# Recommendation model on one Trainium2 core: feature vectors stored by category instead of by example

## The chip, the cores and the metric

The kernel runs on 1 core of one Trainium2 chip. The core has TensorE (PE, with its weight loads shown apart as PEld), VectorE (DVE), ScalarE (ACT), GpSimd (POOL) and SyncE (SP), which run side by side and meet only at semaphores. The metric is device time in microseconds (us) of one execution. Times per instruction are given in ns where they are small.

## The reference

The model is a DLRM: 2048 examples, 26 categories with an embedding row of 128 floats each, and 13 dense numbers that a small network turns into a 27th row of 128. The 27 rows of one example are multiplied with each other in pairs, and the pair products go through a top network.

```python
fm = emb_table[jnp.arange(N_CAT)[None, :], cat_idx]      # (2048, 26, 128)
h = relu(dense_x @ Wd1 + bd1); h = relu(h @ Wd2 + bd2)
dense = relu(h @ Wdf + bdf)                              # (2048, 128)
Z = jnp.concatenate([fm, dense[:, None, :]], axis=1)     # (2048, 27, 128)
S = jnp.einsum('bie,bje->bij', Z, Z)
interactions = S[:, iu, ju]                              # 351 pairs, i < j
x = jnp.concatenate([interactions, dense], axis=-1)
x = relu(x @ Wt1 + bt1)                                  # 479 -> 1024
x = relu(x @ Wt2 + bt2)                                  # 1024 -> 1024
x = relu(x @ Wt3 + bt3); x = relu(x @ Wt4 + bt4)         # -> 512 -> 256
return sigmoid(x @ Wo + bo)
```

## The kernel before, in words

Activations lie with features on the 128 partitions and examples along the free side. The 2048 examples are worked on in 8 parts of 256 (`PARTS`), each part holding 2 tiles of 128 examples. The dense network runs first, for all examples, in pieces of 512.

For each tile of 128 examples five steps make the pair products:

1. GpSimd gathers one embedding row per example and category, 26 indirect DMAs per tile, into `gathered[example, slot, category, 128]` (L487). There are two slots, so tile t waits until tile t-2 has been flipped (`tile_flipped`).
2. "flip": TensorE transposes each category's 128x128 block into PSUM (L741), four categories to a bank of 512 floats, seven banks per tile (six of 4 categories, one of 2). Four banks are used in turn. VectorE copies the even numbered banks to `feats` (L567), ScalarE the odd numbered ones (L654). `feats` has the 128 embedding elements on the partitions. VectorE then adds the dense row (L573) and raises `tile_flipped`.
3. "pair": for each example TensorE loads its 27 columns of `feats` as weights and multiplies them with its first 26 columns, which gives all dot products of that example (L757). An example's result takes 27 partitions. The four sets `s` of 32 examples go to partitions 32s and up, so four neighbouring matmuls write to four different blocks of partitions. A tile has two units of 64 examples. The data are plain float32, and the profile shows each such matmul as two LDWEIGHTS and two MATMUL records. A unit is thus 128 records of each, and the whole run has 32 units, 4096 records of each.
4. The products are copied from PSUM (L579, L658), transposed again ("regroup", L741 with `prods`), copied to `rows`, and
5. transposed once more into the input `x` of the top network ("stack", L770).

The top network (L710) splits every value into a high and a low float32r part and does three matmuls per block. A "strip" is one block of 128 output columns.

The order of all this is a list written out by the program, `STEPS`, which every engine walks through: the flips and pairs of the next part are put between the strips of this part's layers t2 and t3. Every engine works strictly in the order of that list, so TensorE does a pair unit where it stands, and what follows waits for it. A pair unit waits for `tile_flipped`. SP loads the weights. Those of layer t2 don't fit, and their split form is kept in DRAM and loaded again for each part.

Of the kernel before, what the change touches and what calls it, by code (L numbers as in the profile page):

```python
# [12 lines left out]
P = 128  # L13
B, CONT, CATS, VOCAB, E = 2048, 13, 26, 12500, 128
FEATS = CATS + 1
# [6 lines left out]
S = 4  # L22
GROUPS = P // S
UNIT = 16
# [236 lines left out]
def dlrm(nc, xT, idx, table, ident, w1, w, biases, wo, bo, out):  # L261
    ctx = ExitStack()
    with ctx:
        def sb(name, shape, dt=F32):
            return ctx.enter_context(nc.sbuf_tensor(name, shape, dt))
# [2 lines left out]
            return ctx.enter_context(nc.semaphore(name))  # L268

        gathered = sb("gathered", [P, SLOTS, CATS, E])  # L270
        feats = sb("feats", [P, GROUPS, S, FEATS])
        prods = sb("prods", [P, CATS, CHUNK // S])
        rows = sb("rows", [P, S, COLUMNS])
        h1 = sb("h1", [P, 2, 8, CHUNK], F32R)
# [19 lines left out]
        bank = ctx.enter_context(nc.psum_tensor("bank", [P, BANKS, 512], F32))  # L294
# [41 lines left out]

        regions = {"x": x, "h1": h1, "h2": h2}
        wide_regions = {n: regions[n][:].rearrange("p a (k o) w -> p a k (o w)", o=WIDE // CHUNK) for n in ("h1", "h2")}
        feats_flat = feats[:].rearrange("p g s j -> p (g s j)")
        wide_x_raw, wide_w_raw = feats_flat[:, 0:B], feats_flat[:, B:B + 512]  # L340
        stacks_in = [unit[:, b].rearrange("p (h w) -> p h w", h=2) for b in range(2)]
        products = [unit[:, u, 0:UNIT * CATS].rearrange("p (g i) -> p i g", i=CATS) for u in range(2)]
# [22 lines left out]
        def result_at(step, number):  # L365

            if step[0] == "spread":
                return bank[:, step[2], :]
            return acc[:, number % ACCS].rearrange("p h w -> p (h w)")[:, 0:step[1][1]]
# [10 lines left out]
        def acc_target(step):  # L380

            if step[0] == "spread":
                return P, [blocks_in(step, "h1")[:, a, step[2], :] for a in range(2)], None, None
            _, dst, _, _, first = LAYERS[step[2]]
            m = step[3]
            if dst == "dense":
                return P, None, dense[:, columns(step)], first
            if dst == "h4":
                return P, None, h4[:, m, :], first + m
            return P, [blocks_in(step, dst)[:, a, m, :] for a in range(2)], None, first + m  # L390
# [7 lines left out]
        def bank_copies(kind, n, slot):  # L398
            if kind == "flip":
                c, m = FLIPS[n][0], len(FLIPS[n])  # L400
                return [(feats[:, :, :, c:c + m].rearrange("p g s c -> p c s g"),
                         bank[:, slot, 0:m * P].rearrange("p (c s g) -> p c s g", c=m, s=S))]
            out = []
            for c, q in enumerate(REGROUPS[n]):
                given = bank[:, slot, c * P:(c + 1) * P].rearrange("p (s j) -> p s j", s=S)[:, :, 2 * q + 1:FEATS]
                if q < LONG:
                    out.append((rows[:, :, START[q]:START[q] + WIDTH[q]], given))
                else:
                    for half, at in ((slice(0, 64), START[q]), (slice(64, P), START[q] + ODD_TAIL - HEAD)):
                        out.append((rows[half, :, at:at + WIDTH[q]], given[half]))  # L410
            return out

        def stacked(step):

            both = stacks_in[step[2]]
            if step[2] == 0:
                return [(slice(0, HEAD), slice(0, 2), both[0:HEAD])]
            return [(slice(0, 64), slice(2, 3), both[0:64, 0:1, :]),
                    (slice(64, 64 + TAIL), slice(2, 3), both[64:64 + TAIL, 1:2, :])]
# [72 lines left out]
        def _(dve):  # L492
# [36 lines left out]
            for at, step in enumerate(STEPS):  # L529
                kind, now = step[0], SO_FAR[at]  # L530
                if kind == "stack":
                    dve.wait_ge(stack_high, now["stack"] + 1)
                    for height, k, given in stacked(step):
                        final_low = nc.vector.tensor_tensor(x[height, 1, k, :], given,
                                                            x[height, 0, k, :].bitcast(F32), ALU.subtract)
                    final_low.then_inc(low_y, 1)
                elif COUNTS[at]["split"]:

                    height, parts, _, _ = acc_target(step)
                    if kind == "spread":  # L540
                        dve.wait_ge(spread_high, now["spread"] + 1)
                    else:
                        dve.wait_ge(acc_read, now["acc"] + 1)
                    given = result_at(step, now["acc"])[0:height]
                    if with_bias(step):
                        nc.vector.scalar_tensor_tensor(parts[1], given, 0.0, parts[0].bitcast(F32),  # L546
                                                       ALU.max, ALU.subtract).then_inc(low_y, 1)
                    else:
                        nc.vector.tensor_tensor(parts[1], given, parts[0].bitcast(F32), ALU.subtract  # L549
                                                ).then_inc(low_y, 1)  # L550
                if kind == "rest":
                    dve.wait_ge(rest_h, 1)
                    nc.vector.tensor_tensor(wide_x[64:128, WIDE:B], wide_x_raw[64:128, WIDE:B],
                                            wide_x[64:128, WIDE:B].bitcast(F32), ALU.subtract).then_inc(wide_ready, 1)
                if kind == "piece":

                    number = now["piece"]
                    dve.wait_ge(high_w, number + 1)
                    nc.vector.tensor_tensor(piece_target(number, 1), piece_raw(number),  # L559
                                            piece_target(number, 0).bitcast(F32), ALU.subtract).then_inc(low_w, 1)  # L560
                if kind in HALVES:
                    for g, n in enumerate(HALVES[kind][step[-1]]):
                        number = now["bank"] + g
                        if number % 2 == 0:
                            dve.wait_ge(bank_done, number + 1)
                            for to, given in bank_copies(kind, n, number % BANKS):
                                final_copy = nc.vector.tensor_copy(to, given)  # L567
                            final_copy.then_inc(even_bank_read, 1)
                if kind == "flip" and step[-1] == 1:

                    dve.wait_ge(bank_done, SO_FAR[at + 1]["bank"])
                    dve.wait_ge(acc_read, dense_made(step[1]))
                    nc.vector.tensor_copy(  # L573
                        feats[:, :, :, CATS].rearrange("p g s -> p s g"),
                        dense[:, columns(step)].rearrange("p (s t g) -> p t s g", s=S, g=GROUPS)[:, step[2]]
                    ).then_inc(tile_flipped, 1)
                if kind == "pair" and step[3] == 0:
                    dve.wait_ge(unit_done, now["unit"] + 1)
                    nc.vector.tensor_copy(unit_target(step[2], 0), products[0]).then_inc(even_unit_read, 1)  # L579
                if kind == "dense":  # L580
                    dve.wait_ge(high_dense, now["dense"] + 1)
                    nc.vector.tensor_tensor(x[:, 1, 3, :], dense[:, columns(step)],
                                            x[:, 0, 3, :].bitcast(F32), ALU.subtract).then_inc(low_dense, 1)
# [80 lines left out]
        def _(pe):  # L664
            pe.wait_ge(constants_in, 16 * 4)

            for at, step in enumerate(STEPS):
# [12 lines left out]
                if kind == "spread":  # L680
                    m = step[2]
# [6 lines left out]
                if kind == "strip":  # L688
                    src, _, blocks, strips, _ = LAYERS[step[2]]
                    layer, m = step[2], step[3]  # L690
# [8 lines left out]
                    n = PIECE[layer][0]  # L699
# [43 lines left out]
                if kind == "pair":  # L743
                    u = step[3]
                    pe.wait_ge(tile_flipped, now["tile"])
                    pe.wait_ge(odd_bank_read, upto(now["bank"], odd=True))
                    if now["unit"] < 2:
                        pe.wait_ge(unit_zeroed, 1)
                    else:
                        pe.wait_ge((even_unit_read, odd_unit_read)[u], now["unit"] // 2)  # L750
                    if now["stack"] and step[2] == 0:

                        pe.wait_ge(low_y, stack_split(step[1], u))
                    for v in range(UNIT):
                        for s in range(S):
                            one = feats[:, u * UNIT + v, s, :]
                            mm = nc.tensor.matmul(unit[J * s:J * s + FEATS, u, v * CATS:(v + 1) * CATS],  # L757
                                                  one, one[:, 0:CATS], start=True, stop=True)
                    mm.then_inc(unit_done, 1)
# [49 lines left out]
```

## Time and profile before

| | us |
|---|---|
| median of 3 timed runs (lowest, highest) | 652.62 (652.47, 653.67) |
| the profiled execution | 647.76 |
| its span on the core | 645.6 |
| TensorE busy (88% of the span) | 570.7 |
| weight loads busy (84%) | 540.2 |
| GpSimd busy (62%) | 403.0 |
| ScalarE busy (38%) | 242.2 |
| VectorE busy (33%) | 212.9 |

The span is the time from the first to the last instruction in the profile, and the profiled execution's own time is 2.2 us longer. A row of the timeline merges neighbouring instructions of one kind and gives their count. The bracket says how long the engine was idle before them and what it waited for; "issue" is idle time in which the engine waited for nothing that the profile shows. The mean granted TensorE clock over the span is 0.96 of full speed.

### The profile page before, as it was taken

The numbers are of one execution on the slowest core, as the hardware profiler recorded it, in microseconds if no ns is written. First come the engines' busy times: TensorE is split into PE (matmuls) and PEld (weight loads), VectorE is DVE, ScalarE is ACT, GpSimd is POOL, SyncE is SP. The second block draws the span as 40 slices with busy tenths as digits, with TensorE's granted clock in tenths as the row PEclk, the third lists the DMA queues.
The fourth block names the chain that finished last, engine by engine and source line by source line (L and its number), as shares of the span: only waits on it lengthen the run. The fifth ranks groups of instructions, "written<-read, shape, count | busy, mean of one in ns | idle before, by whom it ended". The sixth has DMA issues, their size and how long they took to land.

```text
span 645.6 us, 17984 instructions
## 1 busy us (share of the span) xinstructions
PE 570.7 (88%) x8112; PEld 540.2 (84%) x8112; DVE 212.9 (33%) x438; ACT 242.2 (38%) x506; POOL 403.0 (62%) x421
## 2 busy tenths in 40 slices
PE   1995169959899999989999999899998999899998
PEld 0774158959799999979998989898998999899987
DVE  7754244521433224313322332322331243133111
ACT  2765134522524333414432442343343344244222
POOL 5777777777777777777776777577757775000000
PEclk9998578969999999999998999999999999899999
DMA  6654736994339533763367434943486337400440
GB/s 120 175 117 87 179 53 182 305 363 70 55 54 289 145 56 54 226 208 56 53 169 257 55 55 80 293 102 54 56 262 156 55 55 203 171 3 2 161 165 1
DMA packets 36309, 83.93 MB, mean 130 GB/s; under 512 B 8086, under 2 KB 23966, under 8 KB 30678
## 3 DMA queue, kind: packets, MB, share of 16 engines
q0 software_dynamic: 13312, 27.29, 26.9%
q1 hardware_dynamic: 22360, 55.30, 23.9%
q8 instruction: 64, 1.05, 0.6%
q10 hardware_dynamic: 562, 0.20, 0.2%
q14 instruction: 11, 0.09, 0.1%
HBM read 74.37 MB, written 8.40 MB: 128 GB/s over the span
## 4 chain that ended last, share of the span: by engine, by line
PE 80%; POOL 8%; issue 7%; DVE 2%; DMA 1%; ACT 1%; DVEq 0%
PE acc L710 61%; PE bank L741 9%; POOL gathered L487 8%; PE unit L757 7%; PE unit L770 1%; PE acc L720 1%; DMA raw<-w_t 1%; DMA gathered<-table,row_of 1%; DVE rows L567 0%; DVE wt L559 0%; ACT wt L647 0%; DVE feats L495 0%; ACT h L621 0%; DVE unit L496 0%; DVE h L549 0%
## 5 line engine op out<-in xcount | busy, mean ns | idle before, releaser
L487 POOL DMA_INDIRECT gathered<-table,row_of x416 | 402.3, 967 | 141.2 <-issue 125.6
L710 PE MATMUL acc<-h,wt 128*128 128x256 f32 (+1 forms) x2568 | 342.6, 291 | 9.8 <-issue 6.4
L710 PEld LDWEIGHTS acc<-h,wt 128*128 128x128 f32 x2568 | 322.8, 194 | 17.0 <-issue 8.0
L621 ACT ACTIVATE h<-acc,bias 128x256 fp32r<-128x256 f32 (+1 forms) x104 | 51.1, 491 | 236.6 <-PE acc L710 236.6
L549 DVE TENSOR_TENSOR h<-acc,h 128x256 fp32r<-128x256 f32 (+1 forms) x104 | 46.3, 445 | 282.0 <-ACT acc L622 282.0
L710 PEld LDWEIGHTS acc<-x,wt 126*128 126x128 f32 (+2 forms) x768 | 94.2, 194 | 4.7 <-issue 3.1
L710 PE MATMUL acc<-x,wt 126*128 126x256 f32 (+2 forms) x768 | 96.4, 287 | 1.1 <-DVE h L546 1.0
L757 PE MATMUL unit<-feats 128*27 128x26 f32 x4096 | 53.1, 194 | 22.2 <-issue 17.8
L757 PEld LDWEIGHTS unit<-feats 128*27 128x27 f32 x4096 | 44.0, 106 | 31.9 <-issue 23.3
L741 PE MATMUL bank<-eye,gathered 128*128 128x128 f32 x416 | 53.2, 282 | 17.5 <-DMA gathered<-table,row_of 17.5
L741 PEld LDWEIGHTS bank<-eye,gathered 128*128 128x128 f32 x416 | 48.7, 146 | 18.2 <-DMA gathered<-table,row_of 17.8
L654 ACT ACTIVATE feats<-bank 128x512 f32<-128x512 f32 (+1 forms) x56 | 56.2, 1096 | 9.8 <-PE bank L741 9.0
L567 DVE COPY feats<-bank 128x512 f32<-128x512 f32 (+1 forms) x56 | 55.3, 1060 | 8.1 <-PE bank L741 8.1
L616 ACT ACTIVATE h<-acc 128x256 fp32r<-128x256 f32 x64 | 24.6, 384 | 67.4 <-PE acc L710 67.4
L546 DVE SCALAR_TENSOR_TENSOR h<-acc,h 128x256 fp32r<-128x256 f32 x64 | 27.1, 424 | 63.4 <-ACT h L616 63.4
L622 ACT ACTIVATE acc<-acc,bias 128x256 f32<-128x256 f32 (+1 forms) x104 | 47.5, 457 | 0.0
L559 DVE TENSOR_TENSOR wt<-raw,wt 128x1024 fp32r<-128x1024 f32 (+1 forms) x19 | 22.3, 1182 | 25.8 <-ACT wt L647 25.8
L647 ACT ACTIVATE wt<-raw 128x1024 fp32r<-128x1024 f32 (+1 forms) x19 | 19.3, 1027 | 14.6 <-DMA raw<-w_t 14.6
L567 DVE COPY rows<-bank 128x104 f32<-128x104 f32 (+5 forms) x96 | 17.6, 205 | 16.5 <-PE bank L741 15.6
L658 ACT ACTIVATE prods<-unit 128x416 f32<-128x416 f32 x16 | 8.3, 518 | 37.0 <-PE unit L757 37.0
L686 PE MATMUL bank<-wt 128*128 128x512 f32 x16 | 5.3, 459 | 14.0 <-DVE wt L526 14.0
L741 PE MATMUL bank<-eye,prods 128*128 128x128 f32 x104 | 15.1, 291 | 2.2 <-issue 2.2
(44 smaller groups left out, 165.7 us busy)
## 6 DMA issues: line engine op xcount, KB each, us to landing
wt<-split_t SPq DMA_DIRECT2D x35, 1024.0 KB
raw<-w_t SPq DMA_DIRECT2D x17, 512.0 KB, 4.7
split_t<-wt SPq DMA_DIRECT2D x8, 1024.0 KB, 9.4
gathered<-table,row_of POOLq DMA_INDIRECT x416
raw<-w_d SPq DMA_DIRECT2D x1, 512.0 KB
feats<-xT SPq DMA_DIRECT2D x4, 104.0 KB
rows<-idx SPq DMA_DIRECT2D x1, 208.0 KB, 2.6
raw<-w_df SPq DMA_DIRECT2D x1, 128.0 KB, 5.6
```

Of the source, the lines that this page charges most:

```text
L487: nc.gpsimd.indirect_dma_start(gathered[:, t % SLOTS, c, :], None, table, bass.IndirectOffsetOnAxis(row_of[:, t, c:c + 1], 0)).then_inc(ga ...
L546: nc.vector.scalar_tensor_tensor(parts[1], given, 0.0, parts[0].bitcast(F32), ALU.max, ALU.subtract).then_inc(low_y, 1)
L549: nc.vector.tensor_tensor(parts[1], given, parts[0].bitcast(F32), ALU.subtract).then_inc(low_y, 1)
L559: nc.vector.tensor_tensor(piece_target(number, 1), piece_raw(number), piece_target(number, 0).bitcast(F32), ALU.subtract).then_inc(low_w, 1)
L567: final_copy = nc.vector.tensor_copy(to, given)
L616: nc.scalar.activation(parts[0], source, ACT.Relu).then_inc(acc_read, 1)
L621: nc.scalar.activation(parts[0], source, ACT.Relu, bias=b)
L622: nc.scalar.activation(source, source, ACT.Relu, bias=b).then_inc(acc_read, 1)
L654: final_copy = nc.scalar.activation(to, given, ACT.Copy)
L710: mm = nc.tensor.matmul(result, strip[0:height, a, k, :], given[0:height, b, k, :], start=(n == 0 and (a, b) == (0, 0)), stop=(n == len(bl ...
L741: mm = nc.tensor.transpose(bank[:, number % BANKS, q * P:(q + 1) * P], source, eye[:])
L757: mm = nc.tensor.matmul(unit[J * s:J * s + FEATS, u, v * CATS:(v + 1) * CATS], one, one[:, 0:CATS], start=True, stop=True)
```

## The change

`feats` held, for each embedding element, the 27 values of one example side by side (example outside, category inside). It now holds the 128 examples of one category side by side (category outside, example inside). Its size stays 3456 floats per partition.

- A flip's copy out of PSUM read 512 floats in a row and wrote them 108 elements (432 bytes) apart. Now it reads and writes 512 in a row.
- The copy of the dense row wrote 108 elements apart. Now it writes 128 in a row.
- The pair matmuls read their 27 weight columns and 26 moving columns side by side. Now these lie 128 elements (512 bytes) apart.

The number and order of the instructions on every engine, and all waits, are the same.

```diff
-        feats = sb("feats", [P, GROUPS, S, FEATS])
+        feats = sb("feats", [P, FEATS, P])
...
-        feats_flat = feats[:].rearrange("p g s j -> p (g s j)")
+        feats_flat = feats[:].rearrange("p j n -> p (j n)")
...
         def bank_copies(kind, n, slot):
             if kind == "flip":
                 c, m = FLIPS[n][0], len(FLIPS[n])
-                return [(feats[:, :, :, c:c + m].rearrange("p g s c -> p c s g"),
-                         bank[:, slot, 0:m * P].rearrange("p (c s g) -> p c s g", c=m, s=S))]
+                return [(feats[:, c:c + m, :].rearrange("p c n -> p (c n)"), bank[:, slot, 0:m * P])]
...
                     nc.vector.tensor_copy(
-                        feats[:, :, :, CATS].rearrange("p g s -> p s g"),
+                        feats[:, CATS, :].rearrange("p (s g) -> p s g", s=S),
                         dense[:, columns(step)].rearrange("p (s t g) -> p t s g", s=S, g=GROUPS)[:, step[2]]
                     ).then_inc(tile_flipped, 1)
...
                     for v in range(UNIT):
                         for s in range(S):
-                            one = feats[:, u * UNIT + v, s, :]
+                            one = feats[:, :, s * GROUPS + u * UNIT + v]
                             mm = nc.tensor.matmul(unit[J * s:J * s + FEATS, u, v * CATS:(v + 1) * CATS],
                                                   one, one[:, 0:CATS], start=True, stop=True)
```

## Rows read from the trace of the kernel before

**Rows 1.** The page: busy time by engine, and the granted clock in 40 slices.
```profile
PE 570.7 (88%) x8112; PEld 540.2 (84%) x8112; DVE 212.9 (33%) x438; ACT 242.2 (38%) x506; POOL 403.0 (62%) x421
PEclk9998578969999999999998999999999999899999
```
**Rows 2.** Waits, whole run: engine and line, releaser: us in total, times, longest.
```profile
PE unit L757 <- issue: 17.8, 10, 3.4
PE bank L741 <- DMA gathered<-table,row_of: 17.5, 1, 17.5
PE acc L710 <- issue: 6.4, 4, 3.8
PE unit L757 <- DVE feats L573: 2.0, 2, 1.1
```
**Rows 3.** Groups by line and form, L757: count | busy, mean ns | idle before.
```profile
L757 PE MATMUL unit<-feats 128*27 128x26 f32 x4096 | 53.1, 194 | 22.2 <-issue 17.8 <-DVE feats L573 2.0
```
**Rows 4.** Timeline of TensorE in a part's middle: start, us, operation, count.
```profile
269.66 3.11 PE L710 MATMUL acc<-h,wt 128*128 128x256 f32 x24
272.69 1.80 PE L757 MATMUL unit<-feats 128*27 128x26 f32 x128
274.43 3.13 PE L710 MATMUL acc<-h,wt 128*128 128x256 f32 x24
277.49 0.41 PE L757 MATMUL unit<-feats 128*27 128x26 f32 x28
279.29 1.28 PE L757 MATMUL unit<-feats 128*27 128x26 f32 x100 [1.40 <-issue]
```
**Rows 5.** Timeline, the last tile's unit, after the last gather.
```profile
575.13 1.27 PE L757 MATMUL unit<-feats 128*27 128x26 f32 x128
575.13 1.16 PEld L757 LDWEIGHTS unit<-feats 128*27 128x27 f32 x128
```
**Rows 6.** A unit at half clock: its weight loads, and the stretch (PE, PEld, ..., PEclk).
```profile
135.77 1.90 PEld L757 LDWEIGHTS unit<-feats 128*27 128x27 f32 x125 [3.50 <-issue]
136.00:138.00 2.00, 2.00 (x126) 1.84 (x116) 0.12 (x1) 0.16 (x1) 1.55 (x2) 0.50 1.05 394
```
**Rows 7.** Groups by form: copies with a step in what they write, and without.
```profile
L654 ACT ACTIVATE feats<-bank 128x512 f32<-128x512 f32 x48 | 52.1, 1160 | 9.7 <-PE bank L741 9.0
L567 DVE COPY feats<-bank 128x512 f32<-128x512 f32 x48 | 51.5, 1127 | 8.1 <-PE bank L741 8.1
...
L546 DVE SCALAR_TENSOR_TENSOR h<-acc,h 128x256 fp32r<-128x256 f32 x64 | 27.1, 424 | 63.4 <-ACT h L616 63.4
L616 ACT ACTIVATE h<-acc 128x256 fp32r<-128x256 f32 x64 | 24.6, 384 | 67.4 <-PE acc L710 67.4
...
L579 DVE COPY prods<-unit 128x416 f32<-128x416 f32 x16 | 9.5, 591 | 16.3 <-PE unit L757 16.3
...
L654 ACT ACTIVATE feats<-bank 128x256 f32<-128x256 f32 x8 | 5.7, 711 | 0.1
...
L567 DVE COPY feats<-bank 128x256 f32<-128x256 f32 x8 | 5.2, 654 | 0.0
L546 DVE SCALAR_TENSOR_TENSOR h<-bank,h 128x512 fp32r<-128x512 f32 x8 | 5.0, 684 | 0.6 <-ACT h L603 0.6
...
L603 ACT ACTIVATE h<-bank 128x512 fp32r<-128x512 f32 x8 | 4.1, 604 | 6.2 <-PE bank L686 6.2
```
**Rows 8.** Timeline of tile 1's flip and the start of its unit.
```profile
78.58 5.75 PE L741 MATMUL bank<-eye,gathered 128*128 128x128 f32 x26 [17.48 <-DMA gathered<-table,row_of]
...
84.00 1.08 DVE L567 COPY feats<-bank 128x512 f32<-128x512 f32 x1 [0.58 <-PE bank L741]
84.93 0.27 DVE L573 COPY feats<-dense 128x128 f32<-128x128 f32 x1
...
85.25 2.01 PE L757 MATMUL unit<-feats 128*27 128x26 f32 x148 [0.92 <-DVE feats L573]
```
**Rows 9.** Timeline of VectorE ahead of the unit at 272.69.
```profile
270.03 1.62 DVE L567 COPY feats<-bank 128x512 f32<-128x512 f32 x2
271.48 0.29 DVE L573 COPY feats<-dense 128x128 f32<-128x128 f32 x1
```

## The prediction

> **What bounds the kernel now.** I read the page first. TensorE is busy 88% of the span, at nearly full clock almost throughout, and no other engine passes 62% [rows 1]. So what TensorE does in order is the time, and any other engine counts only where TensorE waits for it. The list of waits says where: TensorE's long waits are one for the second tile's gather (17.5 us, once, near the start) and "issue" stalls, 17.8 us in ten places ahead of pair matmuls and 6.4 us ahead of strips [rows 2]. The copies into `feats` hold TensorE up only twice, 2.0 us together [rows 2]. The timeline of a part's middle shows the pattern: strip, pair unit, strip, pair unit, without a gap except for the stalls, so a pair unit stands squarely on the path [rows 4]. The change speeds up what is off the path (the copies) and alters how TensorE reads what is on it (the pair matmuls). The forecast is a balance of these two.
>
> **The copies: what they give.** Of the 512-float copies that write 432 bytes apart there are 48 on ScalarE at 1160 ns and 48 on VectorE at 1127 ns. The same engines take 604 and 684 ns for 512 floats read from PSUM and written in a row [rows 7]. I price the new copies by these rows: 0.56 us less on ScalarE and 0.44 us less on VectorE, each. That is 96 x 0.5 = 48 us of work removed, and nearly all of it lies beside TensorE. Ahead of the unit at 272.69 VectorE is done with the tile at 271.48 + 0.29 = 271.77, so 0.9 us of slack is there already [rows 4, 9]; the cover is the 3.1 us strip between flip and pair, and it stays. What is on the path are the first two tiles, whose flips stand with no strips between. For tile 0 the gain is worth nothing, since TensorE then waits for tile 1's gather until 78.58 whatever it did before [rows 2, 8]. For tile 1 the transposes end at 78.58 + 5.75 = 84.33, VectorE's last copy at 85.08, the dense row at 85.20, and the unit starts at 85.25 [rows 8]. With 0.68 us for the copy the dense row is through at about 84.9, and TensorE starts 0.3 us earlier. Next the transposes themselves (84.33) would be the limit. Bounds of this term: nothing, and 0.9 us (the whole wait). I take -0.4 us, with a little for the two copies of the first part's units.
>
> **The pair matmuls: what they cost.** A unit is 128 pairs of records. Undisturbed, as after the last gather, 128 weight loads take 1.16 us, the last one about 0.1 of it, so one pair of records goes every (1.16 - 0.10)/127 = 8.3 ns and the unit is 1.27 us of TensorE [rows 5]. Elsewhere the mean is 53.1/32 = 1.66 us of busy time per unit, and 22.2 us of idle time stand ahead of these matmuls [rows 3]. So about 32 x (1.66 - 1.27) = 12 us are pauses inside units and 18 us are stalls in front of or between them, in which the supply of instructions and not the data is late. They are a cover: a slower matmul lets the supply catch up.
>
> No row before shows TensorE reading with a step, so I bound it. From below: no slowdown, 8.3 ns. From above, by the nearest rows, the strided copies. Per element these cost (1127 - 654)/256 = 1.85 ns on VectorE and (1160 - 711)/256 = 1.75 ns on ScalarE, against (684 - 424)/256 = 1.02 and (604 - 384)/256 = 0.86 ns in a row [rows 7], so a factor of 1.8 to 2.0. Those steps are in writing. Reading PSUM with a step of 26 elements costs nothing visible: 416 elements take 591 ns on VectorE, where 424 + 160 x 1.02 = 587 is the price in a row [rows 7]. A factor of 2 on everything makes 16.6 ns per pair of records. The far end takes 1.8 ns for each of the 27 + 26 elements and divides by the four blocks of columns that neighbouring matmuls use: 24 ns.
>
> How much slack is there under 8.3 ns? At half clock 125 weight loads took 1.90 us, so (1.90 - 0.14)/124 = 14.2 ns per pair, 1.7 times as long [rows 6]. If the array alone set the pace it would be 2.0 times. [...]
>
> The sum: 11 ns makes a unit 127 x 11 + 210 = 1.61 us instead of 1.27 where undisturbed. 30 of the 32 units are on the path (tile 0's two end before the wait for the gather). If no pause or stall shrinks, that is 30 x 0.34 = +10.2 us. If pauses inside units take up all of it, since 1.61 is still under the mean of 1.66, it is nothing. I take half, +5.1 us. With the copies, +4.7 us: 647.8 -> 652.5 for the profiled execution, and 652.6 -> 657.3 for the median of the runs, which stands 4.9 us above the profiled one.
>
> [...]
>
> [...]
>
> **Rivals.**
> 1. Strided reading is free. [...] Against it: both other engines pay for a step. Then only the copies count: 652.6 - 0.4 = 652.2, no change. This is the one that ends on the other side. It decides as soon as the pace stays under about 8.8 ns, as the supply pauses swallow 0.06 us per unit. A gain beyond 0.2% would need some 1.3 us, so the whole 2.0 us wait for the copies or a lucky shift of stalls.
> 2. Reading takes twice as long or more, serially. At 16.6 ns a unit is 2.32 us: +1.05 x 30 = 31.5 us uncovered, 0.66 x 30 = 20 us with the pauses taken up, so about 652.6 + 25 = 677. At 24 ns a unit is 3.26 us: 60 us less up to 30 of pauses and stalls, so about +45, 697. For it: the rule of the copies. Against it: a four-way column arrangement that already reads 53 elements in 8.3 ns.
> 3. The copies don't get faster, because what they cost is not the step. The 512-float rows at 604 and 684 ns speak against it, and it is worth 0.4 us only.
>
> **How the numbers follow.** Forecast case (pace 9.5 to 13 ns) 0.38; free 0.34; twice or more 0.26; the rest 0.02. The forecast case's own range is 653 to 664 (supply covers all, or nothing at 12.5 ns: 30 x 0.53 = 16, less half the pauses). The range for 8 in 10 starts at 651, under the free case, and ends at 680, above the doubling at 16.6 ns; the 24 ns case is left out. This kernel can be told from no change beyond 0.2%, 1.3 us. Faster: 0.10, from the free case with luck. Same: 0.28, the rest of the free case and a forecast case that is fully covered. Slower: 0.62.
>
> **What would show it.** The copies into `feats`: about 600 ns on ScalarE and 680 on VectorE; wrong if they stay above 1000. The pace: weight loads of the last two units, 128 in about 1.5 us instead of 1.16; in 1.16 the free case holds, in over 2.2 the second rival. The stalls: "issue" ahead of L757 well under 17.8 us if the supply catches up; if it stays there, the slower pace costs its full 10 us. The second tile's unit starts 0.3 us earlier than 85.25. The forecast is wrong if the weight loads keep their pace, or if TensorE waits for anything in the middle parts that it does not wait for now.

## The result

| | us |
|---|---|
| before, median of 4 runs (lowest, highest) | 652.55 (651.75, 653.67) |
| after, median of 4 runs (lowest, highest) | 675.28 (671.37, 676.07) |
| ratio after to before, 95% interval | 1.0347 (1.0298 to 1.0396) |
| the profiled execution after, its span | 671.37, 669.3 |

The change makes the kernel 3.5% slower. The page of the kernel after, against [rows 1]: busy time by engine, and the granted clock in 40 slices.

```profile
PE 616.1 (92%) x8112; PEld 591.6 (88%) x8112; DVE 206.2 (31%) x438; ACT 260.4 (39%) x506; POOL 415.3 (62%) x421
PEclk9999599989999999999999999999999999999999
```

The granted clock is in tenths of full speed. TensorE is busy 45 us more. ScalarE is busy 18 us more, although its copies got shorter. The groups of the kernel after, by line and form (count | busy, mean ns | idle before), against [rows 3, 7]:

```profile
L756 PE MATMUL unit<-feats 128*27 128x26 f32 x4096 | 106.2, 285 | 3.1 <-issue 1.6 <-DVE feats L572 1.3
L566 DVE COPY feats<-bank 128x512 f32<-128x512 f32 x48 | 31.7, 682 | 9.3 <-PE bank L740 9.3
L653 ACT ACTIVATE feats<-bank 128x512 f32<-128x512 f32 x48 | 28.6, 600 | 14.1 <-PE bank L740 13.3
L572 DVE COPY feats<-dense 128x128 f32<-128x128 f32 x16 | 3.8, 240 | 0.0
```

The copies did what they were priced at (682 and 600 ns instead of 1127 and 1160). The pair matmuls doubled their busy time and lost nearly all their stalls. The timeline of the kernel after, in a part's middle, against [rows 4] and the copies beside it:

```profile
275.73 3.11 PE L709 MATMUL acc<-h,wt 128*128 128x256 f32 x24
278.76 3.21 PEld L756 LDWEIGHTS unit<-feats 128*27 128x27 f32 x128
278.76 3.32 PE L756 MATMUL unit<-feats 128*27 128x26 f32 x128
278.87 2.28 ACT L620 ACTIVATE h<-acc,bias 128x256 fp32r<-128x256 f32 x1 [2.48 <-PE acc L709]
279.66 1.77 ACT L621 ACTIVATE acc<-acc,bias 128x256 f32<-128x256 f32 x1
282.01 3.14 PE L709 MATMUL acc<-h,wt 128*128 128x256 f32 x24
285.08 3.35 PE L756 MATMUL unit<-feats 128*27 128x26 f32 x128
286.33 1.96 DVE L548 TENSOR_TENSOR h<-acc,h 128x256 fp32r<-128x256 f32 x1 [3.62 <-ACT acc L621]
288.36 3.51 PE L709 MATMUL acc<-h,wt 128*128 128x256 f32 x27
```

A unit takes 3.3 us nearly every time, where it took 1.3 to 3.1 with pauses and stalls. Beside it ScalarE needs 2.28 us for an instruction (L620) that takes it 0.47 us elsewhere, and VectorE 1.96 us (L548) instead of 0.43. This varies: of the 96 instructions of either kind on 128x256, the 26 of ScalarE that overlap a unit take 0.47 to 3.11 us, mostly about 2.3, and the 20 of VectorE 0.58 to 1.96 us, mostly under 1.0. So the other engines' work is held up while TensorE reads; how, no row shows. The strips between, 3.1 us for 24 matmuls, are as before.

**Where the 23.7 us of span came from.** Per group of TensorE, busy and idle together. The pair matmuls went from 53.1 + 22.2 to 106.2 + 3.1, that is +34.0. The strips with h and x as input went from 342.6 + 9.8 + 96.4 + 1.1 = 449.9 to 339.6 + 6.2 + 95.1 + 2.1 = 443.0: their own issue stalls fell from 6.4 to 2.7 us, and the mean granted clock rose from 0.96 to 0.985. The transposes and the rest gave back about 3.5: near the start the clock stayed up more, and the 26 transposes of the second tile took 4.69 us instead of 5.75 [rows 8]. 34 - 7 - 3.5 = 23.5, nearly the whole. (The profiled executions are 23.6 us apart, the medians 22.7.)

By stage: at the first "stack" step, behind the first two tiles, the kernel after is 1.2 us ahead (95.25 against 96.40 us). From the third such step to the eighth the mean distance, with four units in it, is 72.2 instead of 68.7 us. That is 3.5 us more, although four units take 8.2 us longer than undisturbed ones did before.

The higher clock near the start goes with the slower units. The stretch from 50 to 100 us in four kernels (pitch132 and copies_only are runs described below), each row: PE, PEld, DVE, ACT, POOL busy, granted clock, DMA share, GB/s. The order is before, copies_only, pitch132, after:

```profile
50.00:100.00 50.00, 23.25 (x596) 20.50 (x597) 19.01 (x33) 16.83 (x27) 38.11 (x40) 0.67 0.52 105
50.00:100.00 50.00, 23.53 (x604) 20.66 (x603) 16.93 (x33) 15.09 (x29) 38.31 (x39) 0.69 0.52 106
50.00:100.00 50.00, 24.64 (x618) 22.90 (x619) 17.84 (x35) 15.78 (x31) 38.12 (x40) 0.80 0.52 107
50.00:100.00 50.00, 27.70 (x614) 25.78 (x613) 17.27 (x34) 15.96 (x31) 38.33 (x38) 0.83 0.51 105
```

The four traces with fast units (the kernel before, copies_only, step2, spaced) have 0.66 to 0.70 there, the ten others 0.76 to 0.83. TensorE is busy with these units just before it waits for the second tile's gather. So part of the loss comes back as clock, in every kernel with slower units.

The waits of TensorE in the kernel after (us in total, times, longest), against [rows 2]:

```profile
PE bank L740 <- DMA gathered<-table,row_of: 17.9, 2, 16.3
PE acc L709 <- issue: 2.7, 2, 2.5
PE unit L756 <- issue: 1.6, 2, 1.3
```

The second wait for a gather is new: 1.6 us at 115.32, ahead of the third tile's transposes, which the kernel after reaches earlier.

### The profile page after: what moved, and what is told of

Same layout as the page of the kernel before. It is cut to its first block, busy times and chain, and to the rows that moved or that the text cites. A ratio compares the mean times of both kernels' runs of the same rounds, so it can differ in the third digit from the quotient of the medians.

```text
span 669.3 us, 17984 instructions
## 1 busy us (share of the span) xinstructions
PE 616.1 (92%) x8112; PEld 591.6 (88%) x8112; DVE 206.2 (31%) x438; ACT 260.4 (39%) x506; POOL 415.3 (62%) x421
## 4 chain that ended last, share of the span: by engine, by line
PE 80%; POOL 12%; issue 5%; DMA 2%; DVE 1%; ACT 0%; DVEq 0%
PE acc L709 57%; PE unit L756 14%; POOL gathered L486 12%; PE bank L740 7%; PE acc L719 1%; PE unit L769 1%; DMA gathered<-table,row_of 1%; DMA wt<-split_t 1%; DVE feats L494 0%; DVE rows L566 0%; ACT h L620 0%; DVE unit L495 0%; DVE h L548 0%; ACT acc L621 0%; DVE feats L493 0%
## 5 line engine op out<-in xcount | busy, mean ns | idle before, releaser
L486 POOL DMA_INDIRECT gathered<-table,row_of x416 | 414.6, 997 | 145.2 <-issue 125.5
L709 PE MATMUL acc<-h,wt 128*128 128x256 f32 (+1 forms) x2568 | 339.6, 290 | 6.2 <-DVE h L548 3.1
L620 ACT ACTIVATE h<-acc,bias 128x256 fp32r<-128x256 f32 (+1 forms) x104 | 93.0, 894 | 249.6 <-PE acc L709 249.6
L548 DVE TENSOR_TENSOR h<-acc,h 128x256 fp32r<-128x256 f32 (+1 forms) x104 | 57.3, 551 | 322.2 <-ACT acc L621 322.2
L756 PEld LDWEIGHTS unit<-feats 128*27 128x27 f32 x4096 | 102.4, 216 | 7.7 <-issue 2.0
L756 PE MATMUL unit<-feats 128*27 128x26 f32 x4096 | 106.2, 285 | 3.1 <-issue 1.6
L709 PE MATMUL acc<-x,wt 126*128 126x256 f32 (+2 forms) x768 | 95.1, 284 | 2.1 <-DVE h L545 1.5
L621 ACT ACTIVATE acc<-acc,bias 128x256 f32<-128x256 f32 (+1 forms) x104 | 69.6, 669 | 0.0
L566 DVE COPY feats<-bank 128x512 f32<-128x512 f32 (+1 forms) x56 | 34.4, 644 | 9.3 <-PE bank L740 9.3
L653 ACT ACTIVATE feats<-bank 128x512 f32<-128x512 f32 (+1 forms) x56 | 30.9, 570 | 14.1 <-PE bank L740 13.3
L566 DVE COPY rows<-bank 128x104 f32<-128x104 f32 (+5 forms) x96 | 17.6, 204 | 15.7 <-PE bank L740 14.7
L685 PEld LDWEIGHTS bank<-wt 128*128 128x128 f32 x16 | 3.4, 221 | 15.0 <-issue 14.3
```

The source lines that it names most:

```text
L486: nc.gpsimd.indirect_dma_start(gathered[:, t % SLOTS, c, :], None, table, bass.IndirectOffsetOnAxis(row_of[:, t, c:c + 1], 0)).then_inc(ga ...
L620: nc.scalar.activation(parts[0], source, ACT.Relu, bias=b)
L621: nc.scalar.activation(source, source, ACT.Relu, bias=b).then_inc(acc_read, 1)
L653: final_copy = nc.scalar.activation(to, given, ACT.Copy)
L709: mm = nc.tensor.matmul(result, strip[0:height, a, k, :], given[0:height, b, k, :], start=(n == 0 and (a, b) == (0, 0)), stop=(n == len(bl ...
```

## The experiments

All but the last start from the kernel after. The measure that tells theories apart is the time of a unit's 128 weight loads in the last tiles, which nothing disturbs. Less the last load's own length, divided by 127, it is the pace of one pair of records. Before: (1.16 - 0.10)/127 = 8.3 ns. After: (3.19 - 0.22)/127 = 23.4 ns, from this row (the expectations say 23.6, less exactly):

```profile
574.12 3.19 PEld L756 LDWEIGHTS unit<-feats 128*27 128x27 f32 x128
```

The diffs are shortened: `n` stands for `s * GROUPS + u * UNIT + v`, the example within the tile, and `weights` and `moving` for the two operands of the matmul. Where the text says that wrong columns are read, the number of elements and everything else are the same. The kernel before ran beside each experiment and took 641 to 657 us, so single times are read beside their own runs of before, and differences under 1% are not read from single runs. The texts behind ">" were written before the run. In them and below, a "line" is a stretch of 16 bytes that starts at a multiple of 16, and a "bank" stands for lines that hold each other up. Both are assumptions of mine under test: the traces show paces, not lines or banks.

**pitch132: the same layout, 528 bytes between categories.**

```diff
-        feats = sb("feats", [P, FEATS, P])
+        feats = sb("feats", [P, FEATS, 132])
```

(The copies write `feats[:, c:c + m, 0:P]`.)

> The kernel after, with the categories 132 elements apart (528 bytes) instead of 128 (512 bytes): still every element of a pair matmul in a 16-byte line of its own, still whole-row copies. Theory A (a step costs because each element is in another line): the pace of the weight loads stays at about 23.6 ns, a unit at 3.3 us, the time at 675 us. Theory B (a step of 512 bytes hits the same bank of SBUF again and again): the pace falls clearly, to between 8.3 and 14 ns, a unit to 1.3 to 2.0 us, ScalarE's and VectorE's copies beside a unit return to 0.47 and 0.43 us, and the time is 650 to 660 us.

Measured: 650.85 us, ratio to before 1.0048 (1.0004 to 1.0091). The first row is this kernel's group, the second the unit's weight loads in its timeline:

```profile
L756 PE MATMUL unit<-feats 128*27 128x26 f32 x4096 | 67.9, 218 | 13.0 <-issue 11.9 <-DVE feats L572 1.2
...
579.52 1.82 PEld L756 LDWEIGHTS unit<-feats 128*27 128x27 f32 x128
```

The pace is (1.82 - 0.15)/127 = 13.1 ns, and ScalarE's L620 is back at a mean of 491 ns. Four unused floats per category take away nearly all of the loss. Theory A, a line for each element and nothing more, falls; but 13.1 is not 8.3 either, so there are two costs.

**pitch129: 516 bytes between categories.**

```diff
+        feats = sb("feats", [P, FEATS, 129])
```

> The kernel after, with the categories 129 elements apart (516 bytes): the place within a line moves on by 4 bytes at each step, and the line by 32 or 33. Theory A: no change, 23.6 ns a pair, 675 us. Theory B with banks told by the line's number: three of four steps stay on the same bank, so the pace stays above 17 ns, 665 to 675 us. Theory B with banks told by the 4-byte word: the pace falls to 8.3 to 14 ns, 650 to 660 us.

Measured: 651.6 us, one run. Weight loads of the last two units:

```profile
577.26 1.94 PEld L756 LDWEIGHTS unit<-feats 128*27 128x27 f32 x128
582.31 1.87 PEld L756 LDWEIGHTS unit<-feats 128*27 128x27 f32 x128
```

That is 13.6 to 14.1 ns. I expected three steps in four to stay on one bank, if banks go by the line; the pace, well under the 17 ns given for that, speaks against it. A step that differs from 512 bytes by 4 is nearly as good as one that differs by 16.

**step4 and step2: elements 16 and 8 bytes apart.**

```diff
-                            one = feats[:, :, s * GROUPS + u * UNIT + v]
+        weights = feats_flat[:, n * 26:n * 26 + 105:4]   # step2: 53:2
+        moving  = feats_flat[:, n * 26:n * 26 + 101:4]   # step2: 51:2
```

> The kernel after, with pair matmuls that read elements 4 apart (16 bytes), each in the line next to the last one's; they multiply the wrong columns. Theory A (a line per element costs): the pace stays near 23.6 ns and the time near 675 us. Theory B (the same bank again and again at 512 bytes): the pace is near 8.3 ns, at most 12, and the time 650 to 660 us.

> The kernel after, with pair matmuls that read elements 2 apart (8 bytes), two per 16-byte line (wrong columns). If the 13.3 ns of the 16-byte step come from having one element per line, two per line brings the pace back to 8.3 ns, or near it (under 9.5). If any step at all is what costs, it stays at 13.3 ns.

Measured: step4 649.98 us, step2 644.91 us, one run each. Rows of the two timelines, step4 first:

```profile
581.01 1.82 PEld L756 LDWEIGHTS unit<-feats 128*27 128x27 f32 x128
```

```profile
576.47 1.17 PEld L756 LDWEIGHTS unit<-feats 128*27 128x27 f32 x128
```

Two elements to 16 bytes cost nothing (8.4 ns); one to 16 bytes costs 13.1 ns, and it is the same whether the elements are 16 bytes apart (step4) or 528 (pitch132). Both theories for step4 missed: A said 23.6 ns, B at most 12. That is the first of the two costs. Elements side by side go at 8.3 ns (the kernel before), two to 16 bytes at 8.4 ns, one at 13.1 ns; no step between 8 and 16 bytes was run.

**step16, step32, step64: 64, 128 and 256 bytes apart.** The same edit with steps of 16, 32 and 64 and starts of `n * 23`, `n * 20` and `n * 14`.

> The same with elements 16 apart (64 bytes). If banks repeat after 512 bytes, there are eight banks in turn and the pace is that of the 16-byte step, 13.3 ns. If they repeat after 64 bytes, it is 23.6 ns. If the cost grows with the step's width in general, it lies between the two.

> The kernel after, with pair matmuls that read elements 32 apart (128 bytes) (wrong columns). The steps of 16 and 64 bytes took 13.3 and 15.4 ns a pair of records, those of 256 and 512 bytes 24 ns and more. If lines are dealt to eight banks of 16 bytes, 128 bytes meets one bank only and is as slow as 512 bytes, 24 ns. If there are sixteen or more, it alternates between two or more banks and lies between 15.4 and 24 ns.

> The kernel after, with pair matmuls that read elements 64 apart (256 bytes) (wrong columns). If a step of 512 bytes is bad because lines repeat their bank after 512 bytes, 256 bytes alternates between two banks and the pace is 13 to 16 ns. If banks repeat after 256 bytes or less, it is 23.6 ns again.

Measured, one run each: 654.97 us (before 653.96), 667.48 us (before 651.03), 687.02 us (before 653.96). Weight loads of a unit in the timelines of step16, step32 and step64:

```profile
585.56 2.08 PEld L756 LDWEIGHTS unit<-feats 128*27 128x27 f32 x128
```

```profile
591.96 2.64 PEld L756 LDWEIGHTS unit<-feats 128*27 128x27 f32 x128
```

```profile
588.11 3.51 PEld L756 LDWEIGHTS unit<-feats 128*27 128x27 f32 x128
```

The paces are 15, 19 and 26 ns (the weight loads of step64's last two tiles vary from 3.26 to 3.98 us). So above the 13.1 ns of one element to 16 bytes there is little at 64 bytes, more than half of the rest at 128, and all of it at 256. Eight banks of 16 bytes don't fit (24 ns was expected at 128 bytes), and neither does a repeat only after 512 bytes (13 to 16 ns was expected at 256). Sixteen banks, a repeat after 256 bytes, would fit these three and 512 bytes, as the expectations of step32 and step64 have it; but it does not explain pitch129, where three steps in four stay on one line number modulo sixteen. The picture of lines dealt in turn to banks stays unproved. One thing more differs between these runs: in step16, step32 and step64 the four column blocks start a whole number of steps apart (1792 bytes, 7 steps, in step64), in the kernel after 128 bytes apart with a step of 512. So the width of the step is not varied alone. What is shown is the order of these access patterns: 16 and 528 bytes best (13.1 ns), then 64 (15), 128 (19), and 256 and 512 (26 and 23.4).

**weights_step and moving_step: the 512-byte step on one operand only.**

```diff
+        weights = feats[:, :, n]          ; moving = feats_flat[:, n * 27:n * 27 + 26]
+        weights = feats_flat[:, n * 27:n * 27 + 27] ; moving = feats[:, 0:CATS, n]
```

> The kernel after, but only the weight loads of the pair matmuls read with the step of 128 elements; the moving operand reads 26 elements side by side (wrong columns, same amount). If both operands queue at one bank and share the cost evenly, the pace is about half way, 12 ns for the 27 elements alone at 23.6/53 = 0.45 ns each. If the cost is the weight load's alone, the pace stays at 23.6 ns. If it is the moving operand's alone, it is 8.3 to 9 ns. [...]

> The mirror image: only the moving operand of the pair matmuls reads with the step of 128 elements, the weights come from 27 elements side by side (wrong columns). Shared evenly: about 12 ns a pair of records. Moving operand alone to blame: 23.6 ns, and about 672 us. Weight load alone to blame: 8.3 to 9 ns.

Measured: 652.75 and 656.85 us (before 653.96), one run each. Weight loads of the last unit, weights_step first:

```profile
583.27 2.16 PEld L756 LDWEIGHTS unit<-feats 128*27 128x27 f32 x128
```

```profile
587.63 2.00 PEld L756 LDWEIGHTS unit<-feats 128*27 128x27 f32 x128
```

The paces are (2.16 - 0.17)/127 = 15.7 and (2.00 - 0.13)/127 = 14.7 ns. Neither operand is to blame alone, and the evenly shared 12 ns was too low for both. ScalarE's L620 has a mean of 495 ns in both: one strided stream does not hold it up. The groups of line 620 in weights_step, then in the kernel after:

```profile
L620 ACT ACTIVATE h<-acc,bias 128x256 fp32r<-128x256 f32 (+1 forms) x104 | 51.5, 495 | 261.5 <-PE acc L709 261.5
```

```profile
L620 ACT ACTIVATE h<-acc,bias 128x256 fp32r<-128x256 f32 (+1 forms) x104 | 93.0, 894 | 249.6 <-PE acc L709 249.6
```

**shifted: both operands at 512 bytes, the moving one started 64 bytes aside.**

```diff
-                                                  one, one[:, 0:CATS], start=True, stop=True)
+                                                  feats[:, :, n], feats[:, 0:CATS, (n + 16) % P], start=True, stop=True)
```

> The kernel after (categories 128 elements apart), but the moving operand of each pair matmul starts 16 elements (64 bytes) beside the weights (another example's columns, so the products are wrong). The step of 512 bytes stays on both operands. Theory C: weights and moving operand of one matmul queue at the same bank because they start at the same place; 64 bytes aside they meet another bank, and the pace falls from 23.7 towards the 16 ns that the weights alone take. Theory D: a step of 512 bytes crowds the bank whatever the place the streams start from, since the four column blocks start 128 bytes apart anyway: 22 to 24 ns.

Measured: 652.24 us (before 651.03), one run. The unit's weight loads, and ScalarE's L620:

```profile
583.09 2.08 PEld L756 LDWEIGHTS unit<-feats 128*27 128x27 f32 x128
...
L620 ACT ACTIVATE h<-acc,bias 128x256 fp32r<-128x256 f32 (+1 forms) x104 | 52.2, 502 | 262.8 <-PE acc L709 262.7
```

15.1 ns instead of 23.4, with the same step on both operands. Theory D falls, and the rows agree with theory C: at 512 bytes the big loss needs both streams with the step and from the same place; 64 bytes aside it is gone. The two strided operands then cost together what one costs alone (15.7 and 14.7 ns), so their costs don't add up. In the kernel after both operands are the same example, so they always start together. That they stay in each other's way for the whole matmul is inferred, and the distance was tried at 64 bytes only, in one run. The delay of ScalarE goes the same way. L620 on 128x256 has a mean of 911 ns in the kernel after and 916 in step64, 535 in step32, and 486 here.

**copies_only: one part of the change alone.**

```diff
-                            one = feats[:, :, s * GROUPS + u * UNIT + v]
+        weights = feats_flat[:, n * 27:n * 27 + 27] ; moving = feats_flat[:, n * 27:n * 27 + 26]
```

> Only one part of the change: the copies into feats write whole rows, the pair matmuls read 27 and 26 elements side by side, as before (so they multiply the wrong columns; nothing else differs). Theory of the prediction: copies about 600 and 680 ns, weight loads at 8.3 ns, 0.3 to 0.5 us less than the kernel before, so 652.1 us, no change. Rival: the copies' time did matter somewhere in the middle, then 648 to 650 us.

Measured: 648.96 us, ratio to before 1.0034 (0.9986 to 1.0082), no difference that can be told. The figure lies in the rival's 648 to 650 us, but the kernel before ran at a median of 649.74 us beside it, so the rival gets no support. The copies take 682 and 599 ns, the weight loads of a unit 1.16 us, and the waits are those of before:

```profile
PE unit L756 <- issue: 16.7, 11, 2.8
PE acc L709 <- issue: 8.9, 4, 3.8
...
PE unit L756 <- DVE feats L572: 1.4, 2, 0.7
```

TensorE's wait for the copies fell from 2.0 to 1.4 us, and nothing more is seen of the 20 us of work saved on VectorE and 24 us on ScalarE.

**spaced: the kernel before, with units further apart.**

```diff
-NEXT_AT = (2, 3, 4, 5, 8, 9, 10, 11, 12, 13, 14, 14)
+NEXT_AT = (1, 2, 3, 6, 7, 8, 9, 11, 12, 13, 14, 14)
```

> The kernel before (old layout), with the flips and pair units of the next part set further apart in the list of steps: pairs at places 3, 6, 9, 11 instead of 4, 5, 10, 11, flips at 1, 2, 7, 8 instead of 2, 3, 8, 9, for all parts but the first. Theory: the issue stalls come from two pair units close together, each 128 pairs of records in about a microsecond, which outrun the supply of instructions; further apart they shrink, by 1 to 2 us in each of six parts, so 641 to 647 us where the kernel before takes 650. Rival: the supply is late whatever the distance, since the count of instructions per strip is the same over a part, or the earlier flips now wait for their gathers: 649 us or more.

Measured: 650.23 us, ratio 1.0023 (0.998 to 1.0067). A miss. The waits of TensorE:

```profile
PE bank L741 <- DMA gathered<-table,row_of: 21.7, 2, 19.8
...
PE acc L710 <- issue: 10.9, 5, 4.0
PE unit L757 <- issue: 9.5, 5, 3.2
PE acc L710 <- DVE h L549: 6.2, 8, 1.5
```

The stalls ahead of the units fell from 17.8 to 9.5 us, but 4.5 of that came up again ahead of strips. The two waits for a gather, 19.8 and 1.9 us, lie at 80 and 118 us, ahead of the parts whose order was changed. In the changed parts, from 179 us on, the "issue" stalls of over 0.2 us fell only from 13.2 to 11.4 us, and strips waited 2.4 us for VectorE (L549) in four places, where the kernel before has no such wait there. So the idle time moved and did not go. That it is a short supply of instructions, over a stretch and not only behind a unit, is inferred: "issue" says only that TensorE waited for nothing that the profile shows. No correct version here beats the kernel before.

## Why the prediction came out as it did

**Right.** TensorE bounds the kernel and a pair unit stands on its path; slower was the likeliest sign. The copies got the priced lengths and are worth nothing that can be told in the total (copies_only). The second tile's unit waited 0.70 us for VectorE instead of 0.92, a gain of 0.2 where I wrote 0.3; it started at 84.55 rather than 85.25 mostly because fewer transposes ran at half clock (the granted clock was 0.64 over them, before 0.52). One sign of being wrong did show, in small: a new wait of 1.6 us for the third tile's gather. The time, 675.3 us, lies in the range (651 to 680), and that is in part luck. The range left out the pace of 24 ns, which is nearly the one that came, and held only because more of the loss was covered than I allowed. That 675 is close to the second rival's 677 for a doubled pace is luck too: the pace is 2.8 times as long, and for that pace I had 697.

**Wrong: the value taken for the pace.** I took 11 ns between bounds of 8.3 and 24, near the lower end, because 14.2 ns at half clock is 1.7 times 8.3 and not 2.0 [rows 6]. I read a small reserve for slower reading out of that, and how much of it a step would use was my estimate. No run shows the 11 ns of the sum, or the 9.5 to 13 of its range with the 12.5 in it; the run gave 23.4 ns, the far end. That the far bound of 24 comes so near is chance: it took 1.8 ns for every element from the strided copies, and the same elements 528 bytes apart go at 13.1 ns. The estimate priced one thing only, a slower stream in each column block, and by its outcome it was not far off there: one element to 16 bytes costs 13.1 ns (pitch132, step4). What it lacked is the cost of the 512-byte step itself, about 2 ns (13.1 to 15.1, pitch132 against shifted), and above all what both operands cost together when they start at one place, another 8 ns (shifted against after: 15.1 to 23.4). That both operands of this matmul are the same columns stands in the code (the 53 elements stand in 27 places), and I did not ask what two readers at one address with one step of 512 bytes do to each other.

**Wrong: the size of the cover.** For a pace of 24 ns I gave 697 us, 60 us less up to 30 and then half of that. Measured, 32 units x (3.32 - 1.27) = 65.6 us of slower reading became 23.7 us. The cover is nearly all used, not by half: the pauses inside units (12.5 us) are gone, the idle time ahead of these matmuls went from 22.2 to 3.1 us, the strips gave 7, and the transposes and the rest, with the better clock near the start, about 3.5; 65.6 - 12.5 - 19.1 - 7 - 3.5 = 23.5. The forecast of 657.3 failed in two sizes with opposite signs: too low a pace, too small a cover. Pitch132 shows the cover by itself: its undisturbed units are 0.66 us longer, 20 us over 30 units, the pauses and the idle time ahead of them shrink by 6 and 9 us, and its time is 0.5% longer (interval 0.04% to 0.9%), 3 us of 650.

**The rivals.** Free reading is ruled out at one element to 16 bytes (13.1 ns, against 8.4 with two), though at 13.1 ns it is almost free in time. Twice or more, serially, which had the copies' factor of 1.8 to 2.0 for it [rows 7]: the pace was right (2.8 times), but "serially" is not what happens. With both operands strided and 64 bytes apart the pace is 15.1 ns, no more than with one of them strided (15.7 and 14.7). That the copies stay slow is ruled out.

**Open.** Which bits of an address decide who collides; why 256 bytes was slower than 512 (its four blocks start whole steps apart, those of the kernel after do not); what "issue" idle time waits for; and how much of the ScalarE and VectorE delay is at their reads or their writes. ScalarE's L621, which reads and writes PSUM but for its bias, grew as well (mean 457 to 669 ns), but it overlaps L620, which writes SBUF. The delays cost TensorE nothing there: its waits for L548 are 3.8 us in four places before and after.

## What to carry to other kernels

Before a layout makes copies cheaper, look at who reads it and how: a copy beside the bottleneck gave nothing back here (copies_only: ratio 1.0034, no difference that can be told), and its reader may be the bottleneck. If TensorE must read with a step, these rows advise against 128, 256 and 512 bytes where both operands come from the same place (19, 26 and 23.4 ns a pair of records; 64 bytes cost little, 15 against 13 ns); a pitch of 132 floats instead of 128 took this kernel from 3.5% slower to 0.5%. And price a slowdown on the bounding engine against its own stalls: here they swallowed about half of it, some 35 of 66 us.

## What was not expected of the hardware

- Other engines can be slowed beside TensorE's reads: beside units whose operands both step by 512 bytes from one place, ScalarE's 128x256 took mostly about 2.3 us instead of 0.47, and VectorE's 0.58 to 1.96 instead of 0.43. With one operand strided, with 528 bytes, or with the operands 64 bytes apart there was hardly any (means of L620 495, 491 and 502 ns against 894).
- A step of two float32 elements cost nothing, 8.4 against 8.3 ns (step2).
- Two operands with a step of 512 bytes cost no more than one (15.1 against 15.7 and 14.7 ns), unless they start at the same place (23.4).
- 4 bytes more per row (516 instead of 512) brought the pace from 23.4 to about 14 ns.
